# A recurrent scan that reads its input in PSUM, one row at a time

**Profile.** One profiled execution on the slowest core, in us unless ns is written; L12 is line 12 of the kernel. 1 busy time (PEld: TensorE's weight loads), 2 busy tenths in 40 slices (PEclk: granted clock), 3 DMA queues, 4 the chain that ended last, 5 costly groups with the idle time before them and its releaser, 6 DMA issues.

```text
span 188.5 us, 2389 instructions
## 1 busy us (share of the span) xinstructions
PE 148.6 (79%) x724; PEld 110.2 (58%) x724; DVE 154.5 (82%) x261; ACT 82.8 (44%) x159; POOL 106.5 (57%) x99
## 2 busy tenths in 40 slices
PE   7697974968787699959949899499794877699493
PEld 6466862765464379737816688268551743277482
DVE  2259829699983999999977999999999999748633
ACT  3695791221164670657424923636314000274530
POOL 1085825199999446676995169579965535400000
PEclk9969999699999999999996999969999558999789
DMA  5999000000000000000001000000010000000101
GB/s 126 358 337 340 4 3 2 0 0 0 0 2 0 3 2 0 0 0 0 3 0 56 0 0 0 0 0 0 0 57 0 0 3 0 0 0 0 56 0 56
DMA packets 6672, 6.63 MB, mean 35 GB/s; under 512 B 1540, under 2 KB 6404, under 8 KB 6664
## 3 DMA queue, kind: packets, MB, share of 16 engines
q1 hardware_dynamic: 6664, 6.53, 10.9%
HBM read 5.48 MB, written 1.05 MB: 35 GB/s over the span
## 4 chain that ended last, share of the span: by engine, by line
DVE 45%; POOL 18%; issue 14%; PE 11%; DMA 4%; ACT 4%; SPq 2%; DVEq 1%; POOLq 0%; ACTq 0%
DVE rec L688 14%; POOL rec L295 9%; DVE rec L679 7%; POOL xm L301 4%; DVE xm L663 4%; DMA x_sb<-in_x 4%; PE pc L959 3%; DVE sx L640 3%; PE pv L1054 2%; POOL v_lo L320 1%; DVE x L726 1%; DVE on L716 1%; POOL sx L313 1%; DVE gated L720 1%; POOL lora_hl L325 1%
## 5 line engine op out<-in xcount | busy, mean ns | idle before, releaser
L295 POOL TENSOR_TENSOR rec<-rec,r_sb 128x512 f32<-128x512 f32 x32 | 47.9, 1508 | 26.6 <-DVE rec L688 26.6
L688 DVE TENSOR_TENSOR_SCAN rec<-decay,rec 128x512 f32<-128x512 f32 x32 | 48.7, 1530 | 0.5 <-DVE rec L679 0.4
L301 POOL TENSOR_TENSOR xm<-xm,xa 128x512 f32<-128x512 f32 x20 | 27.0, 1370 | 8.7 <-DVE xm L663 8.7
L679 DVE TENSOR_TENSOR rec<-pv,k_sb 128x510 f32<-128x510 f32 x32 | 21.0, 672 | 4.0 <-PE pv L1054 4.0
L990 PE MATMUL pa<-xin,w_sb 128*128 128x256 f32 x48 | 15.9, 463 | 6.3 <-DVE xin L643 6.3
L1054 PE MATMUL pv<-v_hi,spread_r 128*128 128x512 f32 x32 | 17.4, 543 | 4.4 <-DVE rec L679 3.6
L663 DVE SCALAR_TENSOR_TENSOR xm<-pa,vec_sb,sx 128x256 f32<-128x256 f32 x40 | 16.7, 472 | 0.1
L990 PEld LDWEIGHTS pa<-xin,w_sb 128*128 128x128 f32 x48 | 9.8, 222 | 10.6 <-DVE xin L643 7.3
L1064 PE MATMUL py<-rec,early_sb 128*32 128x512 f32 x64 | 9.2, 649 | 7.6 <-POOL rec L295 7.6
L1054 PE MATMUL pv<-v_lo,spread_r 128*128 128x512 f32 x32 | 13.8, 430 | 0.0
L1010 PE MATMUL pa<-lora_hl,w_hi 128*128 128x256 f32 x40 | 11.4, 325 | 2.1 <-POOL lora_hl L325 1.4
(11 more groups left out here) (143 smaller groups left out, 351.1 us busy)
## 6 DMA issues: line engine op xcount, KB each, us to landing
x_sb<-in_x SPq DMA_DIRECT2D x1, 768.0 KB, 7.6
late_sb<-in_late SPq DMA_DIRECT2D x1, 768.0 KB, 6.7
out<-y_sb SPq DMA_DIRECT2D x3, 256.0 KB, 2.2
w_sb<-in_w SPq DMA_DIRECT2D x1, 640.0 KB, 5.8
w_sb<-in_w SPq DMA_DIRECT2D x1, 384.0 KB, 3.3
x_sb<-in_x SPq DMA_DIRECT2D x1, 256.0 KB, 2.8
td_sb<-in_td SPq DMA_DIRECT2D x2, 128.0 KB, 5.0
Wk_sb<-in_Wk SPq DMA_DIRECT2D x1, 256.0 KB, 5.8
```

The source lines that it names most:

```text
L295: nc.gpsimd.tensor_tensor(rec[:, c], rec[:, c], r_b, ALU.mult).then_inc(p_ready, 1)
L301: nc.gpsimd.tensor_tensor(xm[j][:], xm[j][:], xa[:, :, 1:L + 1], ALU.add).then_inc(xm_ready, 1)
L679: nc.vector.tensor_tensor(rec[:, c, :, 1:L], by2(pv[c % 2])[:, :, 0:L - 1], k_b, ALU.mult).then_inc(a_ready, 1)
L688: nc.vector.tensor_tensor_scan(rows, decay[:, b, c // G].rearrange("p q t -> p (q t)"), rows, 0.0, ALU.mult, ALU.add).then_inc(scan_done, 1)
```

**Old kernel.**

| what | value |
|---|---|
| median of 3 runs | 189.89 us (189.04 to 191.54) |
| the profiled execution's own time | 190.26 us |
| its span in the profile | 188.5 us |
| TensorE (PE) busy | 148.6 us, 79% |
| VectorE (DVE) busy | 154.5 us, 82% |
| ScalarE (ACT) busy | 82.8 us, 44% |
| GpSimd (POOL) busy | 106.5 us, 57% |
| granted TensorE clock, mean | 0.928 |
| VectorE's share of the chain that ended last | 45% |
| GpSimd's share of that chain | 18% |

**Computes.**

```python
w = jnp.exp(-jnp.exp(time_decay + jnp.tanh(xw @ td_w1) @ td_w2)).reshape(b, l, h, s_)
s0 = state[:, 2:2 + s_].reshape(b, h, s_, s_)

def step(s, rkvw):
    r_t, k_t, v_t, w_t = rkvw
    a = k_t[..., :, None] * v_t[..., None, :]
    out = jnp.einsum('bhi,bhij->bhj', r_t, u * a + s)
    s = a + w_t[..., :, None] * s
    return (s, out)
```

**Change tried.**

`kv` writes its product back into the PSUM bank, all 256 columns of each row. `scan` becomes two instructions of 255 steps, one for each row, which read the product there, take the initial state from `s0` as a scalar for each partition, and write columns 1 to 255 of `rec`. The decays are kept once for both rows, without the zero column. A bank is free for the next spread only after the scans; the order of the calls on VectorE is changed throughout, on TensorE in batch 0 and in the loop, and not on TensorE in the last batch. GpSimd still places the initial states in `rec`.

```diff
             def kv / scan (VectorE)
-                nc.vector.tensor_tensor(rec[:, c, :, 1:L], by2(pv[c % 2])[:, :, 0:L - 1], k_b,
-                                        ALU.mult).then_inc(a_ready, 1)
+                v_c = by2(pv[c % 2])
+                k_b = k_sb[:, b, c // G, :].unsqueeze(1).broadcast_to([P, Q, L])
+                nc.vector.tensor_tensor(v_c, v_c, k_b, ALU.mult).then_inc(a_ready, 1)
...
-                nc.vector.tensor_tensor_scan(rows, decay[:, b, c // G].rearrange("p q t -> p (q t)"), rows, 0.0,
-                                             ALU.mult, ALU.add).then_inc(scan_done, 1)
+                for q in range(Q):
+                    first = s0[:, a, b, q * G + g:q * G + g + 1]
+                    nc.vector.tensor_tensor_scan(rec[:, c, q, 1:L], decay[:, b, a, 0:L - 1],
+                                                 by2(pv[c % 2])[:, q, 0:L - 1], first,
+                                                 ALU.mult, ALU.add).then_inc(scan_done, 1)
             def decays (ScalarE)
-                for q in range(Q):
-                    nc.scalar.activation(decay[:, n, :, q, 1:L], ed[:, :, 0:L - 1], ACT.Exp,
-                                         scale=-1.0).then_inc(w_ready, 1)
+                nc.scalar.activation(decay[:, n], ed[:], ACT.Exp, scale=-1.0).then_inc(w_ready, 1)
             def spread_v, def bonus_sum (TensorE)
-                    pe.wait_ge(a_ready, CHUNKS * b + c - 1)
+                    pe.wait_ge(scan_done, Q * (CHUNKS * b + c - 1))
-                pe.wait_ge(a_ready, CHUNKS * b + CHUNKS - 1)
+                pe.wait_ge(scan_done, Q * (CHUNKS * b + CHUNKS - 1))
             VectorE, loop
                 scan(i, 1)
                 kv(i, 2)
-                kv(i, 3)
                 gated_norm(i - 1)
                 mix(i + 1, 0)
                 mix(i + 1, 1)
+                scan(i, 2)
                 mix(i + 1, 2)
-                kv(i, 4)
-                scan(i, 2)
+                kv(i, 3)
                 residual(i - 1, 0)
...
             VectorE, last batch
             kv(B - 1, 0)
+            scan(B - 1, 0)
+            centre(B - 2)
             kv(B - 1, 1)
-            scan(B - 1, 0)
+            scan(B - 1, 1)
             kv(B - 1, 2)
-            centre(B - 2)
-            scan(B - 1, 1)
+            scan(B - 1, 2)
+            head_rstd(B - 2)
             kv(B - 1, 3)
-            scan(B - 1, 2)
+            scan(B - 1, 3)
             kv(B - 1, 4)
-            head_rstd(B - 2)
-            scan(B - 1, 3)
-            kv(B - 1, 5)
             scan(B - 1, 4)
             gated_norm(B - 2)
+            kv(B - 1, 5)
+            scan(B - 1, 5)
...
             TensorE, loop
                 lora_out(i + 1, 2)
+                spread_v(i, 4)
                 out_product(i - 1, 0)
                 out_product(i - 1, 1)
...
                 lora_out(i + 1, 4)
+                td_out(i + 1)
                 spread_v(i, 7)
-                td_out(i + 1)
-                bonus_sum(i)
                 ffn_k(i - 1, 0)
                 ffn_k(i - 1, 1)
+                bonus_sum(i)
                 project_r(i + 1)
```

**Estimate beforehand.** The prediction took VectorE to set the pace where the change acts. First batch -1, two turns +3.5, last batch -1.6 + 2 + 4.7 gave about +7 us, shaded to +6: 196 us, range 189 to 201.

**Outcome.** The kernel now needs 9.5% more time.

The changed kernel takes 208.76 us (median, 207.21 to 210.3) beside 191.5 us for the kernel before, measured again in ten executions (189.04 to 192.46): a ratio of 1.0947, 95% interval 1.089 to 1.1004. Ratios and their intervals are of the fast runs alone, those within 1.5% of the fastest of the same kernel, so they can differ a little from the quotient of two medians. The profiled execution has a span of 206.1 us, 17.6 us more than before, at a mean granted clock of 0.891.

What follows compares the result with a forecast made beforehand.

Steps and rivals of the forecast that it cites:

- slower as the likeliest side: Whole kernel: slower by over 2% given chance 0.68, within 2% 0.22, faster by over 2% 0.1.
- 1.5 to 2 us for each turn of the loop: Loop: stalls of TensorE's in-order queue cost 1.5 to 2 us on each of two turns, summed as +3.5.
- the output product behind spread 4: Loop, TensorE: the output product stands behind spread 4 and is held up, about 1 us.
- the bonus sum, which waits for scan 6: Loop, TensorE: bonus sum waits for scan 6, the channel mix's later products behind it, ending with 1.9 us of values.
- the forecast of +6: Whole kernel: net change of about +7 us, shaded to +6 because some waits overlap.
- Last batch, forecast at +5.1 us: Last batch: the terms -1.6, +2 and +4.7 us in the forecast's sum.
- The two stalls that were named: Last batch: spread 4, variances and root, about 2 us; spread 6 and unblocking ahead of the gated norm, 2.5 to 3.
- scans right behind their own product: Last batch, VectorE: each such scan waits 0.22 us for its product; about 2 us with all pairs adjacent.
- The scans, forecast at 0.65 us each: VectorE: a 255-step half takes 0.65 us, a pair 1.3; about 7 us less in all, mostly first and last batch.
- GpSimd no longer stretches the scans: VectorE: a scan that reads PSUM should not be stretched where GpSimd works; scans before averaged 1.53 us, undisturbed 1.23.
- Batch 0, forecast at -1 us: First batch: net change of -1 us in the forecast's sum.
- waits that overlap: Whole kernel: some added waits overlap, so the sum of about +7 us was lowered to +6.

Runs made afterwards that it cites:

- four kernels with the same code in batch 0: The changed kernel (208.76 us) and it with TensorE's list rearranged in the loop (197.63 us), in the last batch (201.38 us), or in both (190.16 us).
- both lists put right: Changed kernel with TensorE's list rearranged both in the loop and in the last batch, all else kept: 190.16 us, ratio 0.9937 to the kernel before.

**Why the prediction had the direction and missed the size.**

The forecast was 196 us, with a range of 189 to 201, and slower as the likeliest side; the kernel took 208.76 us.

**Main cause.** A spread is the pair of matmuls by which TensorE puts the values of one chunk into a PSUM bank. When a bank is freed by the scan and no longer by the product, spreads wait for scans; TensorE starts its matmuls in the order of its list, so products that were ready stood behind a spread that was not, and VectorE waited for them. With VectorE's and TensorE's new order but banks freed by the product, the kernel took 192.59 us; with the same order and banks freed by the scan, but none of the new instructions, 210.93 us. And with the changed kernel's own instructions, but spreads, bonus sum, variances, unblocking and output product of the batch before put in other places of TensorE's list, it took 190.16 us against 190.8 us for the kernel before. So the 17 us were the work that the list left behind waiting spreads. The held banks and the new instructions together cost nothing on balance once that work stands ahead. How their costs and gains divide is not shown: with the list put right the two turns of the loop were still 1.1 us longer in sum than before (79.21 us against 78.12), and batch 0 and the last batch 2.4 and 1.0 us shorter, in an execution 2.1 us under that kernel's median; and the new list was not run with banks freed by the product. Of the order in the list the Trainium skill says, in "PSUM — Partial Sum Buffer", section "Engine vs sequencer instructions", that matmuls start and complete in program order. The trace agrees: in the first turn the channel mix's key product, its input written at 86.44 us, started at 90.97 us, directly behind spread 7.

**The step that failed: 1.5 to 2 us for each turn of the loop.** The forecast charged each turn with the output product behind spread 4 (about 1 us) and with the bonus sum, which waits for scan 6 and has the channel mix's later products behind it. It counted nothing for spread 7. But spread 7, which waits for scan 5, stands in the changed list ahead of the channel mix's key product, and so ahead of the bonus sum and all that follows. In the first turn scan 6 had ended at 92.02 us and the bonus sum started only at 93.64: it waited for its place in the list and not for scan 6. From the end of scan 5 (89.90 us) to the end of the gather of the states by head (102.57 us) TensorE ran the spread, the key product, the bonus sum, the projections of r and g, the two receptance products, the values' product and the gather one behind the other: 12.7 us, and VectorE stood for 4.28 us ahead of the gate in each turn. The turns grew by 6.69 and 7.23 us, 13.9 us where 3.5 were forecast: 10.4 of the 11.6 us by which the forecast of +6 missed the 17.6 us of the profiled executions. Putting spreads 4 and 7 and the bonus sum further back in the list gave back 6.5 and 6.4 us of it.

**A second term of that step, the output product behind spread 4, put at about 1 us,** was a wait of 2.13 and 2.33 us ahead of the residual, in part because the output product also ran at the low level of TensorE's clock (below).

**Last batch, forecast at +5.1 us: +6.61 measured.** The two stalls that were named came as named: 2.27 us ahead of the reciprocal, behind spread 4 and the variances (about 2 forecast), and 2.91 us ahead of the gated norm, behind spread 6 and the unblocking (2.5 to 3). A third was overlooked, 2.08 us ahead of the residual, behind spread 7 and the output product. Against them, scans right behind their own product cost less than the 2 us put on them: such a scan starts 0.71 to 0.83 us after its product, where VectorE's next step started 0.58 us after a product before, and seven of the eight pairs stand so, the last having a residual between: about 1 us in all.

**The scans, forecast at 0.65 us each, 1.3 us a pair and about 7 us less in all.** From its start to that of the next step a pair keeps VectorE for 1.29 us (scan started at 153.38, the next product at 154.67), as forecast. But the trace shows a scan with 0.727 us in the mean, so a pair is 1.37 us of busy time, and busy time fell by 4.8 us (48.7 to 43.9): the forecast set the shorter way of counting against the 1.53 us of busy time that a scan had before. That GpSimd no longer stretches the scans was right: all 64 lie between 0.646 and 0.746 us, where the 32 before ran from 1.159 to 2.318 us. The longest of those, at 53.09 us, had GpSimd busy beside it throughout; one of 1.16 us, at 67.22 us, had GpSimd idle. GpSimd's own products fell from 1.508 to 1.278 us in the mean. The Trainium skill has this rule in "SBUF — State Buffer", section "Who interferes with whom": a VectorE instruction with at most one input in SBUF, outside the modes that use both ports, does not contend with GpSimd. The trace agrees, with the numbers just given; of the scan's two large inputs only the decays still lie in SBUF, beside its initial value, one number for each partition.

**Batch 0, forecast at -1 us: -2.93.** In the kernel before, the chain of waits ran through GpSimd from 37.5 us to the end of batch 0; in the changed kernel, with the second chunk scanned earlier and GpSimd's products shortened, it ran through VectorE until 49.2 us and only then through GpSimd. What each gave is not shown, and part of the 2.93 us may be chance: four kernels with the same code in batch 0 ended it between 57.19 and 59.42 us.

**The sum.** The forecast's terms, -1, +3.5, -1.6, +2 and +4.7, come to +7.6 us; it took them as +7 and went down to +6 for waits that overlap. That was the wrong way: in each turn VectorE stood ahead of the residual and again ahead of the gate, 2.13 and 4.28 us in the first turn, one wait after the other.

**What to carry to other kernels.**

When a change lets a buffer go later, read the list of the engine that refills it: what counts is not the refill but all that stands behind it, up to the next thing that a busy engine waits for. Add that chain up from the new release to its last consumer, piece by piece, before putting a price on it. Work that is ready belongs ahead of the refill that is not; here that alone moved the time from 1.0947 to 0.9937 of the kernel before.

**What the hardware showed unexpectedly.**

Behind the longest waits of the stalled list TensorE's clock was low as well. Stretches of the first turn of the changed kernel (columns: stretch, us, busy us of PE, PEld, DVE, ACT, POOL with their instructions, granted clock, DMA share, GB/s):

```profile
86.50:90.00 3.50, 0.14 (x2) 0.04 (x1) 3.50 (x8) 1.47 (x3) 1.70 (x2) 0.92 0.00 0
90.00:93.60 3.60, 3.60 (x10) 2.97 (x11) 3.32 (x6) 0.19 (x1) 3.30 (x3) 0.60 0.01 2
93.60:101.50 7.90, 7.90 (x37) 6.66 (x36) 2.46 (x5) 4.87 (x12) 2.55 (x2) 1.00 0.01 2
72.40:75.90 3.50, 3.50 (x10) 2.75 (x9) 1.34 (x4) 0.00 (x0) 3.00 (x3) 0.51 0.00 0
```

After 3.5 us in which TensorE was busy for 0.14 us, the granted clock was 0.60 in the next 3.6 us, which is mostly the 1.2 GHz level, and 1.00, the 2.4 GHz level, after that. In the stretch from 72.4 us, behind spread 4's wait of 1.86 us, it was 0.51, after 5.3 us (67.0 to 72.3 us) in which TensorE was busy for 2.79 us: the output product's eight matmuls took 3.57 us there, and 1.89 us at a granted clock of 1.00 in the first turn of the kernel before. These 1.7 us lie for the most part inside the 2.13 us that the residual waited: in 1.89 us the product would have ended at 74.28 us, and the residual, which started at 75.26, would have come about 1 us earlier at least (an estimate). In all, the same 724 matmuls kept TensorE busy for 154.9 us in the changed kernel, at a mean granted clock of 0.891, for 148.6 us at 0.928 in the kernel before, and for 148.5 us at 0.945 with both lists put right. So about 6 us of matmul time came with the stalled list, not all of it on the path that sets the end.
